# First step sizes, B/C rows, decays and scans of each image in two chunks of 512 columns, with the gate groups placed around the first two B rows

## The edit

The first step sizes of an image (Abs, Relu, exponential, three squares, three products, sum, DU), the split of the B rows and the first decays go in two chunks of 512 columns. TensorE projects the first 512 columns and spreads their step sizes before it projects the second 512. VectorE scans the first chunk before it makes the step sizes of the second. The gate groups 0 and 1 stand before the first B row, and group 2 between the first and the second B row, in other PSUM banks than before. The spread for the second half of the channels stands in unit 0 behind the B rows 2 and 3, and ScalarE's two instructions on it behind the decays of unit 1. The copy of the C rows stands behind both decays of unit 0. New semaphores (`..._first`) count the first chunk; their declarations, most of the removed functions and some unchanged lines are left out here, as "...".

```diff
+        FIRST_SQUARES = (SPQ[:, 0, :], SPQ[:, 1, :], H[:, 0, :])
...
+        GATE_BANKS = (7, 6, 7, 3)
...
@@ -694,13 +711,16 @@
                     def b_row(t):
                         u, i = STEPS[t]
                         g, n = GROUPS[u // N_STATE], u % N_STATE
-                        if n == 0 and i == 0 and g.index != 1 and g.index != 3 and g.index != 5:
+                        if t == 0:
+                            pe.wait_ge(*low_done_first(1))
+                            pe.wait_ge(*low_first(1))
+                        elif t == 1 or n == 0 and i == 0 and g.index in (2, 4):
                             part = {0: 0, 2: 1, 4: 2}[g.index]
                             pe.wait_ge(*low_done[part](1))
                             pe.wait_ge(*low_act(2 * part + 1))
                         if t < 4:
-                            if t < 3:
-                                pe.wait_ge(*z_act(t + 1))
+                            if t > 1:
+                                pe.wait_ge(*z_act(t))
                         else:
                             pe.wait_ge(*scanned(t - 3))
                         if g.level == 1:
...
-                    for j in range(2):
-                        mm = project(1, j, 0, BANK, F1[:, :, BANK * j:BANK * j + BANK])
-                        mm.then_inc(xp_pe.sem, 1)
-                    for j in range(2):
+                    for j, done in enumerate((dt_first, dt_pe)):
+                        project(1, j, 0, BANK, F1[:, :, BANK * j:BANK * j + BANK]).then_inc(xp_pe.sem, 1)
                         pe.wait_ge(*dts_act(j + 1))
-                        mm = spread_dt(1, 0, 2 + j, 0, BANK, BANK * j)
-                    mm.then_inc(dt_pe.sem, 1)
-                    for n in range(3):
-                        gate_conv(n, RING_BANK + n)
-                    pe.wait_ge(*hi_act(1))
-                    pe.wait_ge(*xc_act(1))
-                    pe.wait_ge(*rest_dve(1))
-                    spread_level_1(1, 1, 0)
-                    ahead = 0
+                        spread_dt(1, 0, 2 + j, 0, BANK, BANK * j).then_inc(done.sem, 1)
+                    gate_conv(0, GATE_BANKS[0])
+                    gate_conv(1, GATE_BANKS[1])
+                    b_row(0)
+                    pe.wait_ge(*z_act(1))
+                    gate_conv(2, GATE_BANKS[2])
+                    b_row(1)
+                    ahead = 2
                     for u in range(N_UNITS):
                         while ahead < min(STEP_AT[u + 1] + 2, N_STEPS):
                             b_row(ahead)
                             ahead += 1
                         if u >= 2:
                             sum_states(u - 2)
+                        if u == 0:
+                            pe.wait_ge(*xc_act(1))
+                            spread_level_1(1, 1, 0)
                         if u < 2:
                             pe.wait_ge(*step_act(2))
-                            gate_conv(3, 3, range(2 * u, 2 * u + 2))
+                            gate_conv(3, GATE_BANKS[3], range(2 * u, 2 * u + 2))
                         for piece in CONV_AFTER.get(u, ()):
...
+                    def keep_high(j):
+
+                        done = (hi_first, hi_act)[j]
+                        act.wait_ge(*xp_pe(j + 1))
+                        nc.scalar.activation(SPL[0:96, BANK * j:BANK * j + BANK], ps[0:96, j, :], ACT.Copy).then_inc(done.sem, 1)
+
+                    def keep_first_low(j):
+                        cs = slice(BANK * j, BANK * j + BANK)
+                        done = (low_first, low_act)[j]
+                        act.wait_ge(*(rest_first, rest_dve)[j](1))
+                        nc.scalar.activation(SPL[32:64, cs], SPLR[32:64, cs], ACT.Copy).then_inc(done.sem, 1)
+                        nc.scalar.activation(SPLT[64:96, cs], SPLR[64:96, cs], ACT.Copy).then_inc(done.sem, 1)
+
+                    def keep_first_c():
+                        act.wait_ge(*rest_dve(1))
+                        nc.scalar.activation(XC[0:2 * N_STATE, 0:L1], psum[0:2 * N_STATE, 0:L1], ACT.Copy).then_inc(xc_act.sem, 1)
...
+                    def first_magnitude(j):
+                        act.wait_ge(*(dt_first, dt_pe)[j](1))
+                        nc.scalar.activation(SPE[:, BANK * j:BANK * j + BANK], ps[:, 2 + j, :], ACT.Abs, bias=vec("dtb1", 0)).then_inc((step_first, step_act)[j].sem, 1)
+
+                    def first_positive(j):
+                        at = ITEMS[0][2].start + BANK * j
+                        nc.scalar.activation(DELTA[:, at:at + BANK], ps[:, 2 + j, :], ACT.Relu, bias=vec("dtb1", 0)).then_inc((step_first, step_act)[j].sem, 1)
+
+                    def first_exponential(j):
+                        e = SPE[:, BANK * j:BANK * j + BANK]
+                        act.wait_ge(*(step_first, step_act)[j](1))
+                        nc.scalar.activation(e, e, ACT.Exp, scale=-1.0).then_inc((exp_first, exp_act)[j].sem, 1)
...
                         if i == 1:
+                            act.wait_ge(*exp_act(1))
+                            act.wait_ge(*quad_act(3))
                             act.wait_ge(*sp_dve(3))
...
 
-                    def first_quad(q, out):
+                    def first_quad(q, j):
                         scale, bias, rest = QUADS[q]
-                        act.wait_ge(*exp_act(1))
-                        nc.scalar.activation(out, SPE, ACT.Square, bias=bias, scale=scale).then_inc(quad_act.sem, 1)
+                        cs = slice(BANK * j, BANK * j + BANK)
+                        act.wait_ge(*(exp_first, exp_act)[j](1))
+                        nc.scalar.activation(FIRST_SQUARES[q][:, cs], SPE[:, cs], ACT.Square, bias=bias, scale=scale)\
+                            .then_inc((quad_first, quad_act)[j].sem, 1)
+
+                    def first_decay(j):
+                        at = ITEMS[0][2].start + BANK * j
+                        a = VEC["Al1"][0]
+                        act.wait_ge(*(sp_first, sp_dve)[j](4))
+                        nc.scalar.activation(DECAY[:, 0, BANK * j:BANK * j + BANK], DELTA[:, at:at + BANK], ACT.Exp, scale=vecs[:, a:a + 1])\
+                            .then_inc((decay_first, decay)[j].sem, 1)
...
-                            act.wait_ge(*(sp_pool(5 * (i - 1) + 4) if i else sp_dve(4)))
+                            if i:
+                                act.wait_ge(*sp_pool(5 * (i - 1) + 4))
...
-                    for j in range(2):
-                        act.wait_ge(*xp_pe(j + 1))
-                        keep_dt(ps[:, j, :], slice(BANK * j, BANK * j + BANK))
-                    keep_rows(0)
-                    steps(0)
-                    exponential(0)
+                    act.wait_ge(*xp_pe(1))
+                    keep_dt(ps[:, 0, :], slice(0, BANK))
+                    keep_high(0)
+                    first_magnitude(0)
+                    first_exponential(0)
+                    act.wait_ge(*xp_pe(2))
+                    keep_dt(ps[:, 1, :], slice(BANK, L1))
                     for q in range(3):
-                        first_quad(q, SPQ[:, q, :] if q < 2 else H[:, 0, :])
-                    keep_low(0)
-                    for n in range(3):
-                        keep_z(n, RING_BANK + n)
-                    decays(0)
-                    steps(1)
+                        first_quad(q, 0)
+                    first_positive(0)
+                    keep_high(1)
+                    keep_first_low(0)
+                    first_magnitude(1)
+                    first_exponential(1)
+                    first_decay(0)
+                    keep_z(0, GATE_BANKS[0])
+                    for q in range(3):
+                        first_quad(q, 1)
+                    first_positive(1)
+                    keep_first_low(1)
+                    first_decay(1)
+                    keep_first_c()
+                    keep_z(1, GATE_BANKS[1])
                     for u in range(N_UNITS):
                         if u + 1 < N_UNITS:
                             decays(u + 1)
-                        if u == 2:
-                            keep_z(3, 3)
+                        if u == 0:
+                            keep_z(2, GATE_BANKS[2])
+                            steps(1)
+                        elif u == 2:
+                            keep_z(3, GATE_BANKS[3])
                             exponential(1)
...
+                    def first_remainder(j):
+                        cs = slice(BANK * j, BANK * j + BANK)
+                        dve.wait_ge(*(hi_first, hi_act)[j](1))
+                        nc.vector.tensor_tensor(SPLR[0:96, cs], ps[0:96, j, :], SPL[0:96, cs], ALU.subtract).then_inc((rest_first, rest_dve)[j].sem, 1)
+
+                    def first_low(j):
+                        cs = slice(BANK * j, BANK * j + BANK)
+                        dve.wait_ge(*(low_first, low_act)[j](2))
```

(80 more changed lines are left out.)

## What the kernel has to compute

```python
xd = jnp.einsum('bdl,kd->blk', x, xw)          # x: 256 channels x 1024 positions
dts, Bs, Cs = xd[..., :R_DT], xd[..., R_DT:R_DT + n], xd[..., R_DT + n:]   # n = 16 states
delta = jax.nn.softplus(jnp.einsum('blr,dr->bld', dts, dtw) + dtb)
dA = jnp.exp(delta[..., None] * (-jnp.exp(Al)))
dBx = delta[..., None] * Bs[:, :, None, :] * xt[..., None]
def step(h, inp):                              # along the 1024 positions
    da, dbx, c = inp
    h = h * da + dbx
    return (h, jnp.einsum('bdn,bn->bd', h, c))
...
out = out1 * jax.nn.silu(z)                    # z: the gate, a 1x1 convolution of the image
```

## Baseline

| | before |
|---|---|
| time, median of 3 runs | 6162.77 us (6161.47 to 6164.64) |
| profiled execution | 6162.12 us, span 6160.4 us |
| TensorE matmul (PE) busy | 5492.5 us, 89% |
| VectorE (DVE) busy | 4428.3 us, 72% |
| GpSimd (POOL) busy | 3159.0 us, 51% |
| ScalarE (ACT) busy | 2533.9 us, 41% |

### Its profile

The page is one execution under the profiler, slowest core; times in us unless marked ns, Lnnn a source line. Parts: engine busy times, 40 slices in busy tenths (PEclk is TensorE's granted clock), DMA queues, the critical chain, the costliest instruction groups (busy, mean ns, idle before and its releaser), DMA issues. The chain is left out here.

```text
span 6160.4 us, 51990 instructions
## 1 busy us (share of the span) xinstructions
PE 5492.5 (89%) x17792; PEld 2535.4 (41%) x17792; DVE 4428.3 (72%) x5786; ACT 2533.9 (41%) x3400; POOL 3159.0 (51%) x1524
## 2 busy tenths in 40 slices
PE   8889997899978998789987899878998789988899
PEld 4343443434434344343433444334443344433444
DVE  5976669766696666966579665796757967589574
ACT  3533345333453334533344343543435434254342
POOL 3854438444384544835348353573536735267352
PEclk9999999999999999999999999999999999999999
DMA  4410024100241003400034000340003300133001
GB/s 167 144 53 0 28 94 146 45 0 28 101 147 38 1 28 114 154 18 1 28 121 150 14 1 28 128 147 11 1 33 132 138 11 1 41 133 132 7 1 41
DMA packets 101762, 401.14 MB, mean 65 GB/s; under 512 B 11464, under 2 KB 12512, under 8 KB 96864
## 3 DMA queue, kind: packets, MB, share of 16 engines
q1 hardware_dynamic: 101440, 397.20, 18.2%
HBM read 379.16 MB, written 17.99 MB: 64 GB/s over the span
## 5 line engine op out<-in xcount | busy, mean ns | idle before, releaser
L1691 POOL TENSOR_TENSOR arena<-arena 128x1024 f32<-128x1024 f32 x512 | 1205.7, 2359 | 1080.8 <-DVE arena L1393 923.2
L1731 POOL TENSOR_TENSOR arena<-arena 128x1024 f32<-128x1024 f32 x448 | 1079.1, 2409 | 1155.7 <-ACT arena L1310 1100.8
L1393 DVE TENSOR_TENSOR_SCAN arena<-arena,ps 128x512 f32<-128x512 f32 x1024 | 1267.1, 1237 | 0.2
L733 PE MATMUL ps<-arena,ident 128*128 128x512 f32 x2048 | 983.3, 599 | 18.2 <-POOL arena L1691 18.2
L1123 ACT ACTIVATE arena<-arena,vecs 128x1024 f32<-128x1024 f32 x512 | 587.1, 1147 | 625.2 <-DVE arena L1393 621.9
L1310 ACT ACTIVATE arena<-ps 128x1024 f32<-128x1024 f32 x512 | 519.4, 1024 | 666.0 <-PE ps L920 648.1
L1550 DVE TENSOR_REDUCE maxima<-ps 128x1 f32<-128x1024 f32 x512 | 607.5, 1220 | 245.3 <-PE ps L897 240.7
L708 PE MATMUL ps<-scans,sel 96*128 96x512 bf16 x1024 | 368.5, 389 | 327.6 <-DVE arena L1393 324.3
L918 PE MATMUL ps<-qk_parts 128*128 128x512 f32 x2048 | 622.4, 426 | 24.9 <-DVE arena L1563 14.8
L1373 DVE TENSOR_TENSOR ps<-arena,ps 128x512 f32<-128x512 f32 x768 | 516.2, 672 | 18.3 <-PE ps L708 16.8
L930 PE MATMUL ps<-arena 128*64 128x512 f32 x2048 | 522.3, 611 | 0.0
(11 more groups left out here) (170 smaller groups left out, 7643.7 us busy)
## 6 DMA issues: line engine op xcount, KB each, us to landing
arena<-c_rows SPq DMA_DIRECT2D x552, 512.0 KB, 3.6
arena<-in_x SPq DMA_DIRECT2D x34, 1024.0 KB, 7.9
arena<-in_fc SPq DMA_DIRECT2D x8, 2048.0 KB, 13.3
out<-arena SPq DMA_DIRECT2D x32, 512.0 KB, 2.7
arena<-in_proj SPq DMA_DIRECT2D x9, 1024.0 KB, 4.8
scans<-in_c SPq DMA_DIRECT2D x8, 1024.0 KB, 5.4
arena<-in_c SPq DMA_DIRECT2D x8, 1024.0 KB, 9.3
scans<-in_fc SPq DMA_DIRECT2D x1, 4096.0 KB, 18.9
```

The costliest lines, as they stand in the source:

```text
L733: mm = pe.matmul(out, ident[:], HC[:, u % 3, BANK * k:BANK * k + BANK], start=False, stop=n == N_STATE - 1)
L1393: ins = nc.vector.tensor_tensor_scan(h[:, cs][:, w], DECAY[:, u % 2, cs][:, w], ring(t)[:, w], start, ALU.mult, ALU.add)
L1691: ins = nc.gpsimd.tensor_tensor(HC[:, u % 3, :], H[:, u % 3, :], CB[:, j % 3, :], ALU.mult)
L1731: nc.gpsimd.tensor_tensor(sums, PR[:, 0, :] if kt == 1 else sums, PR[:, i % 4, :], ALU.add).then_inc(den_pool.sem, 1)
```

## A guess before measuring

Scan 1, behind the second chunk's softplus, was taken to bound the rest (+1.1 us), then TensorE's late spread, shifting the eighth scan about 4.2 us. Eight images: +34 us at most, taken as +30: 6193 us, range 6165 to 6210.

## On the chip

The kernel now needs 1.0% more time.

The changed kernel took 6224.59 us (median of 4 runs, 6221.10 to 6231.92) against 6162.12 us: ratio 1.0102, interval 1.0085 to 1.0120, slower by about 62 us, 7.8 us per image.

What follows compares the result with a forecast made beforehand.

Steps and rivals of the forecast that it cites:

- slower was forecast: Whole kernel: slower by over 0.2%, chance 0.68; within 0.2%, 0.20; faster by over 0.2%, 0.12.
- The first scan comes about 4 us earlier: Start of each image: first chunk's work halved, B row 0 at 853.3, scan 0 at 854.5, about 4 us earlier.
- The second chunk's softplus stands behind the first scan, and the second scan comes 1.1 us later: VectorE after scan 0: scan 1 starts near 861.6 us against 860.52, +1.1 us.
- the 7.1 us of the sum: Scan 0 to scan 1: scan 1.22, softplus operations about 0.67 each, B row 0.5, two drives 1.3.
- Spread, gate halves, convolution pieces and first sums follow in order behind the B rows: TensorE: spread near 861.0, B row of 870.30 near 874.5, eighth scan about 4.2 us later.
- Later stretches don't give it back: After the eighth scan: stretches run at VectorE's pace, so its shift of about 4.2 us stays.
- The way out: Projections at later matmuls' pace, spread's wait absorbed: groups at 844.0, scan 1 near 859.3, -1.2 us per image, 6153 us.

## Afterwards

### Why the prediction was wrong

**Main cause.** The kernel is slower because the change lets TensorE run dry before the second B row and puts the work that used to fill such a gap, the spread of the second half's step sizes, behind the B rows that wait for the second chunk. TensorE idled for 2.95 us, its granted clock fell from 1.00 to 0.50 for 10.2 us or more in every image, and the spread and the half gate group, 1.98 and 1.88 us before, took 3.78 us each in front of the next B row, for which VectorE waited 5.96 us. With the gap filled by unused matmuls and the order kept, the clock stayed at 1.00 in five of eight images, the wait was 1.93 us in these, and the kernel took 6197.1 us instead of 6224.6. With the spread alone moved behind the B rows in the kernel before, it took 6196.5 us; with matmuls in the spread's old place as well, 6166.0 us against 6159.7 us. The Trainium skill, page "TensorE: Matmul & The Clock Gate", section "HAM oscillation — how this bites in real kernels", tells of a kernel whose TensorE work is shorter than the wait before the next, so that each piece starts at the low clock again. Here, too, the trace reads 1.00 before the wait and 0.50 behind it, but the wait of 2.95 us was shorter than the gate groups before it, 7.13 + 3.60 us.

Point by point; the prediction was 6193 us (6165 to 6210), the measured time is 6224.6 us, and slower was forecast:

- *The first scan comes about 4 us earlier.* Right: counted from the start of the projections 4.20 us in the mean of the images, by the table of stages 3.78 us (77.10 instead of 80.88 us).
- *The second chunk's softplus stands behind the first scan, and the second scan comes 1.1 us later.* Right in kind, somewhat small: from the first to the second scan 7.66 us against the 7.1 us of the sum, and the second scan 1.74 us later counted from the projections, 2.16 us by the table (77.10 + 7.66 against 80.88 + 1.72). In the second image, on whose rows the sum stood, it was 0.27 us later; that image had the latest first scan of the eight in the kernel before, 22.86 us behind the projections against 19.88 to 21.71 us in the others.
- *Spread, gate halves, convolution pieces and first sums follow in order behind the B rows, so that the ninth B row and the eighth scan lose 3.1 us more.* This is the step that failed: the time it gave the spread and the half gate group. The prediction priced the spread at 1.98 us, its time at full clock in the kernel before, and shows no working for the rest of the 3.1 us; though it had just taken TensorE's work out of the place ahead, that the spread and the half gate group (1.88 us before) would run at half pace after the wait, 3.78 us each, was not in it. With the clock kept up the order costs nearly what the sum gave it: 14.16 us from the second to the eighth scan against 10.80 us before, 3.36 us. The changed kernel took 18.49 us there: 18.49 - 14.16 = 4.33 us per image more, 35 us in eight.
- Why the order costs 3.36 us: in the kernel before, with the spread behind the same B rows and its old place filled, the same stretch took 10.88 us at full clock, 0.08 us more than before. There the spread began 2.5 us ahead of the second scan; in the changed kernel it began 1.0 us behind it in the second image (0.8 us with the gap filled), where the sum had it 0.6 us ahead, because the B rows in front of it wait for the second chunk's rows and for ScalarE's copies of the gate groups.
- *Later stretches don't give it back.* Right: 1.06 us of the rest came back, of 9.85 us. It can't be pinned on the change, since the rest goes from 664.8 to 668.8 us among the images of the kernel before, with where the clock falls in them.
- *The way out: the projections at the faster pace, the spread's wait absorbed, 6153 us.* It didn't come. The gate groups started at 853.09 - 7.97 = 845.12 us, earlier than the 846.3 us of the sum, later than the 844.0 us of this way; and the wait grew.

The sum per image in the profiled executions: half clock 4.33, order 3.36, later second scan 2.16, rest -1.06: 8.79 us, times eight 70 us of the measured 69.8 us. Moving only ScalarE's copy of the C rows one place earlier changed the wait from 5.96 to 5.25 us and the kernel took 6239.8 us, so late C rows are not behind it; with the spread put into TensorE's gap as well the wait was 0.58 us and the kernel took 6199.6 us.

The kernel with the spread in the gap still takes 38 us more than the one before. By the table of stages, per image: first scan 1.63 us earlier, from the first to the second scan 5.65 us more, from there to the eighth 2.46 us more, rest 1.78 us less, 4.70 us in all. So most of it is the second chunk's chain on VectorE, of which the earlier first scan pays back little.

Left open is what brings the clock down in other places. In the third image of the kernel before, TensorE was busy for 15.84 of 16.00 us, the last of it with the spread and the first B rows, and the clock fell all the same, for 3.4 us. Where it falls differs between images of one kernel, and no run shows by what rule; so the filled gap shows that the gap matters here, and not that a busy TensorE always keeps the clock up.

### What to carry to other kernels

Before moving a matmul off a stretch in which TensorE waits, look at the granted clock there and price the work behind the wait at half pace as well as at full pace; an engine that is not the bottleneck can become it by idling. Here half pace cost time only where the slowed work stood in front of something that another engine waits for: 3.4 us of it cost the scans of the kernel before nothing, 10.2 us of it, with the spread and the half gate group in front of a B row, cost the changed one 4.33 us per image. A chain's first part that comes earlier is worth nothing if the second part that bounds the steady stretch does not. And where totals move by clock in places that an edit doesn't touch, compare stages, not totals.

### What the runs showed of the hardware

- With the spread moved behind the B rows in the kernel before, TensorE waited 2.08 us ahead of the first B rows, and the clock read 0.50 around the first two scans for 6.8 or 10.2 us in every image; without the move it read 0.50 there for 3.4 us in six images and not at all in two. Adding 2.10 us of matmuls in the spread's old place left 3.4 us in three images and none in five, and took the kernel from 6196.5 to 6166.0 us: unused work made the kernel faster.
- Four matmuls in the gap of the changed kernel, which left waits of only some 0.4 us between the B rows, still saw 0.72 in the stretch behind; five short ones more kept 1.00 in five of eight images.
- The clock also fell behind 16 us in which TensorE was busy for 15.84 us, in the third image of the kernel before (0.50 from 1620.2 to 1623.5 us).
- Moving one 1.0 us copy on ScalarE cost 15 us in eight images. Some 400 us later it had a stretch at a clock of 0.60 in all eight, at 3.4 us each, which the changed kernel had in three.
